# A gated cross-attention and mixture-of-experts block: the first shared expert in groups of 512 tokens, the ranking of tokens inside the experts' block

## The chip, the cores and the metric

One core of a Trainium2 chip runs the whole program in one launch. The metric is the device time in microseconds (us). Everything is float32; a product is made of three passes over operands that are split into a high and a low part ("hi", "lo", type fp32r), since one pass keeps too few digits.

## The reference, cut to what matters

```python
x = x + jnp.tanh(g_xattn[0]) * _L0_xattn_ref(_layernorm(x), ctx_2048, ...)
x = x + jnp.tanh(g_ffn[0]) * _L0_ffn_ref(_layernorm(x), ...)
...
h = _rmsnorm(x, norm_w); flat = h.reshape(-1, H)            # 4096 tokens, H = 1024
topk_w, topk_ids = lax.top_k(softmax(flat @ router_w.T), 4)  # 32 experts
gu = lax.ragged_dot(xs, w1, group_sizes)                     # xs: rows sorted by expert
ys = lax.ragged_dot(silu(g) * u, w2, group_sizes)
shared = silu(flat @ sg) * (flat @ su) @ sd
out = residual + routed + shared
```

## The kernel before, in words

4096 tokens are 32 tiles of 128 (TT). The program is a row of blocks, each of which starts when all engines have left the one before it: `project_queries`, `project_keys`, `attention`, `close_attention` (output product, both norms, the router's logits and top 4; names `c_...`), `rank_tokens` (`r_...`), `experts` (`e_...`).

`close_attention` makes one tile in a step. TensorE does 48 matmuls of the output product, then transposes h of the tile before (L1053) and makes the logits of the tile before that (L1062, L1064). ScalarE copies the transposed h out of PSUM as `ht_hi` (L923), VectorE makes `ht_lo`; there is one buffer for both, and `high_of_h` waits until the logits of the tile before have read it. VectorE's `close` makes the norms and h (L996). The stores of h and of the base rows are issued from ScalarE's queue.

`rank_tokens` counts, on VectorE, how many tokens each expert has and where each token goes in the sorted order. It is a chain in which each instruction waits for the one before (`link`). TensorE does five small matmuls in it. Beside it, SyncE loads the first part of the shared expert's weights (`opening_raw`, four buffers), ScalarE casts it (L1162) and GpSimd subtracts (L1145), one chunk of 128x1024 after another.

`experts` goes through 34 segments: the first half of the shared expert (32 tiles), 32 routed experts (145 tiles in this data), the second half of the shared expert (32 tiles). In a tile's step TensorE does 48 matmuls into `gu` with 128 tokens stationary and 512 columns of w1 moving, eight transposes of the next tile's rows (L1582), 24 matmuls of the second product of the tile before (`y_ps`), and four transposes of the activations (L1620). ScalarE and VectorE split `xt` and `at` into parts, the weights of the next segment too. GpSimd loads the rows of the tiles and, beside the first segment, writes the table of tokens (128 indirect transfers). SyncE's queue loads weights into the ring of four `raw` buffers, each after the low part of an earlier one is made, and in the first segment fills the unused rows of `y_rows`, one transfer waiting for the other (L1357). The three passes are in `three_passes`:

```python
    nc.tensor.matmul(out, a[0], b[0], start=first, stop=False)
    nc.tensor.matmul(out, a[1], b[0], start=False, stop=False)
    return nc.tensor.matmul(out, a[0], b[1], start=False, stop=last)
```

Of the kernel before, what the change touches and what calls it, by code (L numbers as in the profile page):

```python
# [50 lines left out]
class Tools:  # L51


# [9 lines left out]
    def sem(self, name):  # L63
        return self.ctx.enter_context(self.nc.semaphore(f"{self.stage}_{name}"))

# [4 lines left out]
def carry(eng, ticks):  # L70


    eng.sem_inc(ticks, 1)
# [67 lines left out]
def project_queries(nc, x, wq_t, bq_col, q_parts, context, ctx_t, wk_t, wv_t, later):  # L141

    with ExitStack() as ctx:
        t = Tools(nc, ctx, "q")
        ticks = t.sem("ticks")
        ident = t.sb("ident", [P, P], F32)
        w_high = t.sb("w_hi", [P, KC, DM], F32R)
        w_low = t.sb("w_lo", [P, KC, DM - 2 * P], F32R)
        w = [[w_high[:, :, m * P:(m + 1) * P] for m in range(KC)],
             [w_low[:, :, m * P:(m + 1) * P] for m in range(KC - 2)] + later.w_lo]  # L150
# [3 lines left out]
        xn = t.sb("xn", [P, 2, DM], F32)  # L154
# [16 lines left out]
        q_stored = t.sems("q_stored", 2)  # L171
# [6 lines left out]
        with nc.Block() as block:  # L178
# [71 lines left out]
            def _(dve):  # L250
                def norm(n, half, slot):
# [15 lines left out]
                    nc.vector.tensor_scalar(xn[:, slot, :], x_in[:, slot, :], mean_var[:, 0:1], rstd[:, :],  # L267
# [36 lines left out]
            def _(pe):  # L304
                pe.wait_ge(s_id, 2)

                def transpose_tile(n, tile):
                    pe.wait_ge(xn_ready, n + 1)
                    after(pe, tp_lo, n - 1)
                    for c in range(KC):  # L310
                        done = nc.tensor.transpose(tp[tile % 2][:, c, :], xn[:, tile % 2, c * P:(c + 1) * P],
                                                   ident[:, :])
# [23 lines left out]
class AttentionLoads:  # L336
# [4 lines left out]
    def __init__(self, nc, ctx, q_parts, k_parts, v_rows, mask_rows):  # L341
# [4 lines left out]
        self.w_lo = [self.qs_full[1][:, 2 * s:2 * s + 2, :].rearrange("p a (b f) -> p (a b) f", f=P) for s in range(2)]  # L346
        self.ks = [t.sb(f"ks{s}", [self.ROWS, SEQ], F32R) for s in range(2)]
        self.vs = [t.sb(f"vs{s}", [P, ST, HD], F32) for s in range(self.RING)]
        self.ms = t.sb("ms", [P, ST, SEQ], BF16)
        self.qk_in, self.v_in = t.sems("qk_in", 2), t.sems("v_in", self.RING)  # L350
# [16 lines left out]
    def values(self, sp, i, slot):  # L367

        sp.dma_start(self.vs[slot][:, :, :], self.vv[i]).then_inc(self.v_in[slot], 16)


def project_keys(nc, ctx_t, context, bk_col, bv_row, k_parts, v_rows, mask_s, mask_b, mask_rows, first):


    with ExitStack() as ctx:
# [6 lines left out]
        ct = [[t.sb(f"ct_hi{s}", [P, KC, SEQ], F32R), t.sb(f"ct_lo{s}", [P, KC, SEQ], F32R)] for s in range(2)]  # L382
# [14 lines left out]
        k_stored, v_stored = t.sems("k_stored", 2), t.sems("v_stored", 2)  # L397
        mask_in, mask_ready, mask_stored = t.sem("mask_in"), t.sem("mask_ready"), t.sem("mask_stored")
# [1299 lines left out]
```

## Time and profile before

| what | value |
|---|---|
| median of 3 runs | 5895.67 us (5888.12 to 5895.7) |
| the profiled execution | 5889.11 us, span 5887.6 us, granted clock 0.988 |
| PE busy | 5733.9 us (97%) |
| DVE, ACT, POOL busy | 2984.5, 2182.0, 1504.6 us |
| DMA | 803.68 MB, mean 137 GB/s |

PE is TensorE, PEld its weight loads, DVE VectorE, ACT ScalarE, POOL GpSimd, SP SyncE; a q behind a name is the engine's sequencer or queue. The time of an execution is its span and some 1.5 us around it.

### The profile page before, as it was taken

How to read it: one execution, taken by the hardware profiler on the slowest of the kernel's cores; microseconds unless marked ns; L12 is line 12 of the kernel's file. 1: busy time of each engine (PE TensorE's matmuls, PEld its weight loads, DVE VectorE, ACT ScalarE, POOL GpSimd, SP SyncE). 2: the span in 40 equal slices, each digit the busy share in tenths (PEclk: the TensorE clock that was granted, in tenths of full speed). 3: DMA queues.
4: the chain of work that ended last, by engine and by line, in shares of the span. 5: the costliest groups of instructions: out<-in, count | busy, mean ns of one | idle time of the engine just before them, and what ended most of it. 6: DMA issues, size and time to landing. Idle time of an engine off the chain costs nothing.

```text
span 5887.6 us, 95266 instructions
## 1 busy us (share of the span) xinstructions
PE 5733.9 (97%) x29977; PEld 4619.5 (78%) x29978; DVE 2984.5 (51%) x5176; ACT 2182.0 (37%) x4142; POOL 1504.6 (26%) x1944
## 2 busy tenths in 40 slices
PE   8999899999999959999999999999999999999998
PEld 7879666666678848888888888888888888888887
DVE  5433899999967762223333333333333333335545
ACT  2222899999922221112333333323233222321110
POOL 0012766666634432221000000000000000002322
PEclk9999999999999979999999999999999999999999
DMA  4345333333344434523444444434344334335655
GB/s 153 133 156 155 96 84 87 81 82 87 76 142 150 156 119 164 182 93 119 147 146 142 146 146 143 143 120 154 118 148 142 114 135 142 132 116 198 212 208 192
DMA packets 319724, 803.68 MB, mean 137 GB/s; under 512 B 68688, under 2 KB 112376, under 8 KB 318816
## 3 DMA queue, kind: packets, MB, share of 16 engines
q1 hardware_dynamic: 196032, 385.56, 21.1%
q0 software_dynamic: 65808, 223.14, 11.4%
q10 hardware_dynamic: 57744, 193.49, 8.6%
q8 instruction: 42, 0.69, 0.0%
q14 instruction: 98, 0.80, 0.0%
HBM read 595.83 MB, written 231.39 MB: 141 GB/s over the span
## 4 chain that ended last, share of the span: by engine, by line
PE 63%; DVE 0%; DMA 0%; ACT 0%; issue 0%; POOL 0%; ACTq 0%; DVEq 0%; POOLq 0%
PE e_gu L115 13%; PE e_gu L113 13%; PE e_gu L114 13%; PE e_y_ps L115 6%; PE e_y_ps L114 6%; PE e_y_ps L113 6%; PE e_xt_ps L1582 3%; PE e_at_ps L1620 2%; DVE e_y_out L1544 0%; DMA e_base<-base_rows 0%; DVE e_y_out L1535 0%; DVE e_xt_lo L128 0%; DVE e_act L1554 0%; ACT e_act L1482 0%; ACT e_xt_hi L1451 0%
## 5 line engine op out<-in xcount | busy, mean ns | idle before, releaser
L1554 DVE TENSOR_TENSOR e_act<-e_act,e_gu 128x512 f32<-128x512 f32 x209 | 143.5, 687 | 1385.1 <-ACT e_act L1482 1385.1
L629 POOL TENSOR_SCALAR a_sm<-a_sm,a_rsum 128x512 f32<-128x512 f32 x1024 | 690.9, 694 | 305.5 <-DVE a_rsum L714 305.4
L651 ACT ACTIVATE a_sm<-a_sm,a_least 128x512 f32<-128x512 f32 x1024 | 737.4, 744 | 21.6 <-issue 20.1
L1482 ACT ACTIVATE e_act<-e_gu 128x512 f32<-128x512 f32 x209 | 124.7, 597 | 1646.2 <-PE e_gu L115 1646.2
L708 DVE CUSTOM_DVE_ANT_0 a_sm<-a_s,first_ms 128x512 f32<-128x512 f32 x1024 | 686.3, 691 | 21.5 <-PE a_s L751 15.7
L113 PE MATMUL e_y_ps<-e_w_hi,e_at_hi 128*128 128x512 f32 x1672 | 669.8, 401 | 7.3 <-DVE e_at_lo L128 7.3
L113 PE MATMUL e_gu<-e_w_hi,e_xt_hi 128*128 128x512 f32 x1712 | 675.8, 395 | 0.0
L115 PE MATMUL e_gu<-e_w_lo,e_xt_hi 128*128 128x512 f32 x1712 | 667.7, 390 | 0.0
L114 PE MATMUL e_gu<-e_w_hi,e_xt_lo 128*128 128x512 f32 x1712 | 667.0, 390 | 0.0
L115 PE MATMUL e_y_ps<-e_w_lo,e_at_hi 128*128 128x512 f32 x1672 | 653.9, 391 | 0.0
L114 PE MATMUL e_y_ps<-e_w_hi,e_at_lo 128*128 128x512 f32 x1672 | 652.7, 390 | 0.0
L113 PE MATMUL e_gu<-opening_w_hi,e_xt_hi 128*128 128x512 f32 x1632 | 645.5, 396 | 1.9 <-DVE e_xt_lo L128 1.9
L115 PE MATMUL e_gu<-opening_w_lo,e_xt_hi 128*128 128x512 f32 x1632 | 637.5, 391 | 0.0
L114 PE MATMUL e_gu<-opening_w_hi,e_xt_lo 128*128 128x512 f32 x1632 | 636.8, 390 | 0.0
L762 PE MATMUL a_tp<-a_ident,a_sm 128*128 128x128 f32 x4096 | 617.8, 273 | 13.4 <-POOL a_sm L629 7.7
L1404 POOL COPY e_index<-e_tokens 128x1 int32 x145 | 36.4, 251 | 2249.8 <-PE e_xt_ps L1582 2249.8
L762 PEld LDWEIGHTS a_tp<-a_ident,a_sm 128*128 128x128 f32 x4096 | 509.8, 140 | 96.1 <-POOL a_sm L629 11.6
L751 PE MATMUL a_s<-first_ks,first_qs 97*128 97x512 f32 x1024 | 501.6, 492 | 7.0 <-POOL a_ident L122 6.2
L115 PEld LDWEIGHTS e_gu<-e_w_lo,e_xt_hi 128*128 128x128 f32 x1712 | 321.3, 188 | 67.7
L114 PEld LDWEIGHTS e_gu<-e_w_hi,e_xt_lo 128*128 128x128 f32 x1712 | 321.8, 188 | 64.0
L751 PEld LDWEIGHTS a_s<-first_ks,first_qs 97*128 97x128 f32 x1024 | 194.8, 190 | 225.4 <-DVE a_least L708 210.4
L113 PEld LDWEIGHTS e_gu<-e_w_hi,e_xt_hi 128*128 128x128 f32 x1712 | 321.6, 188 | 63.6
(214 smaller groups left out, 10309.8 us busy)
## 6 DMA issues: line engine op xcount, KB each, us to landing
opening_raw<-in_w SPq DMA_DIRECT2D x408, 512.0 KB, 4.9
y_rows<-e_y_out ACTq DMA_DIRECT2D x145, 512.0 KB, 2.6
first_qs<-q_parts SPq DMA_DIRECT2D x192, 256.0 KB
q_parts<-first_qs POOLq DMA_DIRECT2D x64, 512.0 KB, 2.9
opening_x<-h_rows POOLq DMA_DIRECT2D x64, 512.0 KB, 5.1
e_base<-base_rows ACTq DMA_DIRECT2D x64, 512.0 KB, 6.4
y_rows<-h_rows SPq DMA_DIRECT2D x48, 512.0 KB, 4.6
q_x_in<-in_x SPq DMA_DIRECT2D x32, 512.0 KB, 3.5
```

Of the source, the lines that this page charges most:

```text
L113: nc.tensor.matmul(out, a[0], b[0], start=first, stop=False)
L114: nc.tensor.matmul(out, a[1], b[0], start=False, stop=False)
L115: return nc.tensor.matmul(out, a[0], b[1], start=False, stop=last)
L629: nc.gpsimd.tensor_scalar(sm[r][:, n, :], sm[r][:, n, :], rsum[:, r, n:n + 1], 1.0, ALU.mult, ALU.mult).then_inc(p_norm, 1)
L651: nc.scalar.activation(sm[r][:, n, :], sm[r][:, n, :], ACT.Exp, bias=least[:, r, n:n + 1], scale=-1.0, accum_out=total[:, r, n:n + 1]).the ...
L708: nc.vector.tensor_tensor_reduce(out=sm[r][:, n, :], in0=s1[BANK[r * ST + n]][:, :], in1=ms[:, n, :], scale=-SCALE, scalar=3.0e38, op0=ALU ...
L751: nc.tensor.matmul(s1[BANK[q]][:, :], qs[slot % 2][:, r, n * P:(n + 1) * P], ks[slot % 2][:, :], start=True, stop=True).then_inc(s1_ready, 1)
L762: done = nc.tensor.transpose(tp[kt // 2][:, kt % 2, n * P:(n + 1) * P], sm[r][:, n, kt * P:(kt + 1) * P], ident[:, :])
L1482: nc.scalar.activation(act_sb[:, :], gu[:, 0, :], ACT.Silu).then_inc(silu_ready, 1)
L1554: nc.vector.tensor_tensor(act_sb[:, :], act_sb[:, :], gu[:, 1, :], ALU.mult).then_inc(act_ready, 1)
L1582: done = nc.tensor.transpose(xt_ps[:, c, :], x[:, c * P:(c + 1) * P], ident[:, :])
L1620: done = nc.tensor.transpose(at_ps[:, c, :], act_sb[:, c * P:(c + 1) * P], ident[:, :])
```

## The change

1. `close_attention` also stores both parts of the transposed h of every tile in `h_cols` (two transfers of 512 KB in a step, on ScalarE's queue, behind the second square root); `high_of_h` waits for them. At its end the weights of the first shared half are cast and subtracted, into the buffers of `w` (now `w0`), which the output product has left.
2. `rank_tokens` is gone as a block. Its instructions are on VectorE inside the first group of the first segment, in four pieces and a last one; the one-hot matrix is made again for each choice.
3. The first segment is eight groups of four tiles. w1 is stationary (128 columns), and 512 tokens of `h_cols` move, as four runs of 128. Nothing is transposed. The second product is as before, with `xt_ps` and `y_ps` as its two PSUM buffers. SyncE loads the high parts of a group into two buffers and the low parts into one, and issues 11 filling transfers in a row in each of six groups.
4. The first routed expert begins with nothing in flight: its rows are gathered once 31 results are out, and ScalarE and VectorE wait until all base rows are stored. The low parts of its weights share their memory with the groups' buffers.
5. The identity is made once for all blocks; the first values of attention are loaded inside `attention`; some semaphores last for the whole program.

```diff
+                sp.wait_ge(ht_stored, 32 * ST)
+                early.group(sp, 0, 0)
+                early.group_low(sp, 0)
+                for c in range(early.PARTS):
+                    after(sp, early.w_lo, c - (early.RING - 1))
...
                 def step(i, half, slot, last):
                     if not last:
                         add_bias(i + 1, half + slot, 1 - slot)
+                    if last:
+                        for c in range(3):
+                            low_of_weights(c)
...
                 def high_of_h(i):
                     act.wait_ge(ht_ready, i + 1)
                     after(act, lg_ready, i)
+                    after(act, ht_stored, i * 32)
...
+                def first_product(i, slot, m, u, fresh):
+                    for c in range(KC):
+                        if fresh:
+                            pe.wait_ge(w_lo, c + 1)
+                        cols = slice(u * FF + m * P, u * FF + (m + 1) * P)
+                        done = three_passes(nc, gu[:, u, :].rearrange("p (k t) -> p k t", k=ST),
+                                            [part[:, c, cols] for part in w1[0]],
+                                            [g_hi[slot][:, :, c, :], g_lo[:, :, c, :]], c == 0, c == KC - 1)
+                    done.then_inc(u_ready if u else g_ready, 1)
...
+                def group(i, half, slot, last):
+                    opening = isinstance(i, int) and i == 0
+                    pe.wait_ge(early.high_in[slot], half * 16 + 16)
+                    pe.wait_ge(early.low_in, i * 16 + 16)
+                    for m in range(FC):
+                        after(pe, g_silu, i * FC + m)
+                        first_product(i, slot, m, 0, opening and m == 0)
+                        after(pe, g_act, i * FC + m)
+                        first_product(i, slot, m, 1, False)
+                        if opening and m == 1:
+                            ranks()
...
+                    for k in range(ST):
+                        after(pe, gy_out, i * ST + (k - 1))
...
+                                done = three_passes(nc, y_pair[k % 2][:, cols],
+                                                    [part[:, c, k * P:(k + 1) * P] for part in at_g],
+                                                    [part[:, c, cols] for part in w2], c == 0, c == FC - 1)
...
+                act.wait_ge(gb_stored, TT * 16)
+                act.wait_ge(g_alo, GROUPS_OF_4 * FC)
+                act.wait_ge(s_fill, (GROUPS_OF_4 - 2) * FILL * 16)
                 high_of_x(0)
```

ScalarE at the last tile of `close_attention`, up to its first rows in the next block. Before (L945 and L949 are the square roots, L923 copies the transposed h):

```order
L945 ACTIVATE c_small<-c_small 128x1
L947 ACTIVATE c_zsq,c_small<-c_z 128x1024
L949 ACTIVATE c_small<-c_small 128x1
L929 DMA h_rows<-c_h 128x1024
L930 DMA base_rows<-c_base 128x1024
L923 CAST c_ht_hi<-c_tp 128x1024
L864 UNCONDITIONAL_BRANCH
L1156 UNCONDITIONAL_BRANCH
L1159 ACT_TABLE_LOAD
L1159 ACTIVATE r_ex<-r_ex 128x128
L1162 CAST opening_w_hi<-opening_raw 128x1024 x8
```

The same place now (L962 casts the first shared weights, L956 stores the transposed h, L943 copies it):

```order
L943 CAST c_ht_hi<-c_tp 128x1024
L962 CAST w_hi<-early_raw 128x1024 x4
L980 ACTIVATE c_small<-c_small 128x1
L982 ACTIVATE c_zsq,c_small<-c_z 128x1024
L984 ACTIVATE c_small<-c_small 128x1
L956 DMA h_cols<-c_ht_hi 128x1024
L956 DMA h_cols<-c_ht_lo 128x1024
L962 CAST w_hi<-early_raw 128x1024
L949 DMA h_rows<-c_h 128x1024
L950 DMA base_rows<-c_base 128x1024
L962 CAST w_hi<-early_raw 128x1024
L943 CAST c_ht_hi<-c_tp 128x1024
```

Four of the eight casts stand ahead of the last tile's first square root, two behind it, and two behind the last copy of transposed h. GpSimd's subtractions at the same place, now (L918 makes the base row, L923 subtracts):

```order
L906 TENSOR_TENSOR c_xb<-c_x_in,c_bo_wide 128x1024
L918 TENSOR_TENSOR c_base<-c_x,c_gated_z 128x1024
L923 TENSOR_TENSOR w_lo<-early_raw,w_hi 128x1024 x3
L918 TENSOR_TENSOR c_base<-c_x,c_gated_z 128x1024
L923 TENSOR_TENSOR w_lo<-early_raw,w_hi 128x1024 x5
L866 UNCONDITIONAL_BRANCH
```

Three subtractions stand ahead of the last base row and five behind it; before, all eight were in the block of the ranking. VectorE in the first group, from the second result of the activations (L1640) to the third; `early_raw` is the memory in which the ranking keeps its tables:

```order
L1595 TENSOR_SCALAR early_raw<-early_raw 128x32
L1596 TENSOR_TENSOR early_raw<-e_xt_ps,early_raw 128x1024
L1553 TENSOR_TENSOR early_raw<-kept_expert,e_iota_e 128x1024
L1602 TENSOR_TENSOR early_raw<-early_raw 128x1024
L1603 TENSOR_REDUCE early_raw<-early_raw 128x32
L1640 TENSOR_TENSOR e_act<-e_act,e_gu 128x512
L133 TENSOR_TENSOR e_w_lo<-e_act,e_w_lo 128x512
```

These are the end of the third piece of the ranking and the activations behind it; the ranking's instructions stand ahead of an activation that TensorE waits for.

## Rows read from the trace of the kernel before

**Rows 1.** Waits of PE: engine, line, waited for, us in total, times, longest.
```profile
PE r_rank L1251 <- DVE r_sums L1193: 31.8, 1, 31.8
```

**Rows 2.** Timeline of PE, first tile of the experts: start, duration, engine, line, operation.
```profile
2165.74 0.80 PE L113 MATMUL e_gu<-opening_w_hi,e_xt_hi 128*128 128x512 f32 x1 [1.40 <-DVE e_xt_lo L128]
...
2179.42 1.03 PE L1582 MATMUL e_xt_ps<-e_ident,opening_x 128*128 128x128 f32 x8
...
2182.19 0.50 PE L113 MATMUL e_gu<-opening_w_hi,e_xt_hi 128*128 128x512 f32 x1 [0.55 <-DVE e_xt_lo L128]
```

**Rows 3.** Timeline of PE, one later tile of the first shared segment.
```profile
2317.07 1.03 PE L1582 MATMUL e_xt_ps<-e_ident,opening_x 128*128 128x128 f32 x8
2317.86 0.48 PE L113 MATMUL e_y_ps<-e_w_hi,e_at_hi 128*128 128x512 f32 x1
...
2323.40 0.60 PE L1620 MATMUL e_at_ps<-e_ident,e_act 128*128 128x128 f32 x4
2323.76 0.48 PE L113 MATMUL e_gu<-opening_w_hi,e_xt_hi 128*128 128x512 f32 x1
...
2325.92 0.39 PE L113 MATMUL e_gu<-opening_w_hi,e_xt_hi 128*128 128x512 f32 x1
...
2334.53 0.39 PE L115 MATMUL e_gu<-opening_w_lo,e_xt_hi 128*128 128x512 f32 x1
2334.76 1.03 PE L1582 MATMUL e_xt_ps<-e_ident,opening_x 128*128 128x128 f32 x8
```

**Rows 4.** Timeline of PE, the first product of the first routed expert.
```profile
2730.71 0.48 PE L113 MATMUL e_gu<-e_w_hi,e_xt_hi 128*128 128x512 f32 x1
```

**Rows 5.** Timeline of DVE, the ranking.
```profile
2111.48 4.42 DVE L1179 TENSOR_TENSOR r_hot<-kept_expert,r_iota_e 128x4096 bf16<-128x4096 f32 x1 [1.37 <-POOL r_before L1141]
...
2126.68 2.20 DVE L1192 COPY r_sums<-r_sums 128x32 bf16<-128x32 bf16 x1
...
2136.75 0.20 DVE L1192 COPY r_sums<-r_sums 128x128 bf16<-128x128 bf16 x1
...
2148.18 5.00 DVE L1222 TENSOR_TENSOR r_pick<-r_hot,r_place 128x1024 f32<-128x1024 bf16 x4
2153.22 4.42 DVE L1223 TENSOR_REDUCE r_slot_f<-r_pick 128x128 f32<-128x4096 f32 x1
```

**Rows 6.** Timelines of ACT and of POOL, end of close_attention and the ranking.
```profile
2086.23 1.01 ACT L923 CAST c_ht_hi<-c_tp 128x1024 fp32r<-128x1024 f32 x1 [6.67 <-PE c_lg L1064]
2090.28 0.20 ACT L945 ACTIVATE c_small<-c_small 128x1 f32<-128x1 f32 x1 [3.04 <-DVE c_small L980]
...
2102.37 1.01 ACT L923 CAST c_ht_hi<-c_tp 128x1024 fp32r<-128x1024 f32 x1 [9.24 <-PE c_tp L1053]
...
2092.39 2.34 POOL L907 TENSOR_TENSOR c_base<-c_x,c_gated_z 128x1024 f32<-128x1024 f32 x1 [11.18 <-DVE c_gated_z L987]
...
2114.45 21.73 POOL L1145 TENSOR_TENSOR opening_w_lo<-opening_raw,opening_w_hi 128x1024 fp32r<-128x1024 f32 x8 [3.09 <-ACT opening_w_hi L1162]
```

**Rows 7.** Windows: stretch, us, busy (instructions) by engine, clock, DMA share, GB/s.
```profile
1662.00:2083.00 421.00, 417.71 (x2189) 355.93 (x2188) 326.59 (x572) 111.33 (x185) 173.23 (x62) 1.00 0.41 150
```

**Rows 8.** Groups of instructions by line: busy, mean ns, idle before.
```profile
L128 DVE TENSOR_TENSOR e_w_lo<-opening_raw,e_w_hi 128x1024 fp32r<-128x1024 f32 x272 | 319.7, 1222 | 90.1 <-ACT e_w_hi L1445 88.9
L1445 ACT CAST e_w_hi<-opening_raw 128x1024 fp32r<-128x1024 f32 x272 | 270.4, 1048 | 93.9 <-DMA opening_raw<-in_w 72.0 <-issue 19.6 <-DVE e_y_out L1535 2.3
L128 DVE TENSOR_TENSOR e_xt_lo<-e_xt_ps,e_xt_hi 128x512 fp32r<-128x512 f32 x418 | 268.0, 683 | 3.1 <-ACT e_xt_hi L1451 3.1
```

**Rows 9.** DMA issues: KB each, median us to landing (the last in 5320 to 5870).
```profile
opening_raw<-in_w SPq DMA_DIRECT2D x408, 512.0 KB, 4.9
h_rows<-c_h ACTq DMA_DIRECT2D x32, 512.0 KB, 2.7
context_first<-in_ctx_t SPq DMA_DIRECT2D x4, 2048.0 KB, 13.6
e_base<-base_rows ACTq DMA_DIRECT2D x31, 512.0 KB, 8.0
```

More of the change, by code:

```diff
@@ L51 @@
 class Tools:
+    whole = None
     def __init__(self, nc, ctx, stage):
@@ L64, in sem, with lasting @@
         return self.ctx.enter_context(self.nc.semaphore(f"{self.stage}_{name}"))
+    def lasting(self, name, n):
+        return [self.whole.enter_context(self.nc.semaphore(f"{self.stage}_{name}{i}")) for i in range(n)]
     def sems(self, name, n):
@@ L145, in project_queries @@
         ticks = t.sem("ticks")
[L146 to L150, printed above, removed]
+        ident = kept.ident
+        w = [[part[:, :, m * P:(m + 1) * P] for m in range(KC)] for part in w0]
         w_raw = t.sb("w_raw", [P, 2, KC, P], F32)
@@ L422, in _ @@
                 sp.wait_ge(k_stored[0], 16)
-                for s in range(2):
-                    sp.wait_ge(v_stored[s], 16 * ST // 2)
                 for i in range(2):
                     first.queries_and_keys(sp, i, 0, i)
-                    first.values(sp, i, i)
             @block.gpsimd
@@ L601, in load_values @@
                     carry(sp, ticks)
-                    first.values(sp, i, slot % RING)
+                    sp.dma_start(vs[slot % RING][:, :, :], first.vv[i]).then_inc(v_in[slot % RING], 16)
+                for i in range(2):
+                    load_values(i, i)
                 def load_weights(c):
@@ L943, in step @@
                         high_of_h(i - 1)
+                    if last:
+                        for c in range(4):
+                            high_of_weights(c)
                     act.wait_ge(s_var, i + 1)
@@ L1315, in routed @@
             def routed(e, slot, kind_before):
-                begin = bound(eng, e - ROUTED_0)
+                begin = 0 if isinstance(e, int) and e == ROUTED_0 else bound(eng, e - ROUTED_0)
                 end = bound(eng, e - ROUTED_0 + 1)
@@ L1321, in routed @@
                 close_segment(e, slot)
-            shared(0, "shared", None, 0)
-            routed(1, 1, "shared")
+            eng.wait_ge(s_ranked, 1)
+            routed(1, 1, None)
             routed(2, 0, "routed")
@@ L1409, in _ @@
                         .then_inc(x_in, 16)
+                gather_x(0)
+                with pool.Fori(1, first) as t:
+                    gather_x(t)
                 def gather(n):
@@ L1470, in store @@
                     carry(act, ticks)
-                    dst = {"shared": bv, "routed": yv, "last": outv}[kind][t - TT if kind == "routed" else n]
+                    dst = yv[t] if kind == "routed" else outv[n]
                     act.dma_start(dst, y_out[:, :]).then_inc(y_stored, 16)
@@ new lines, in choices_of_tokens @@
+                def choices_of_tokens():
+                    link(nc.vector.tensor_tensor(ex[:, :, :], kept.top[:, :, 0:TOPK],
+                                                 kept.top[:, :, 0:1].to_broadcast([P, TT, TOPK]), ALU.subtract))
+                    dve.wait_ge(s_c, 3)
+                    for k in range(TOPK):
+                        hot_of(k)
+                        link(nc.vector.tensor_copy(taken, hot) if k == 0 else
+                             nc.vector.tensor_tensor(taken, taken, hot, ALU.add))
@@ L1549, in _ @@
+                for c in range(KC, PARTS):
+                    split(0, 0, c)
+                in_pairs(dve, GROUPS_OF_4, group)
+                dve.wait_ge(gb_stored, TT * 16)
                 dve.sem_inc(y_right, 1)
@@ new lines, in ranks @@
+                def ranks():
+                    at, done_at = at_v["sums"]
+                    pe.wait_ge(s_c, 3)
+                    pe.wait_ge(s_v, done_at)
+                    for u in range(2):
+                        tiles_of = slice(u * TT // 2, (u + 1) * TT // 2)
+                        nc.tensor.matmul(rank[:, tiles_of, :], ones[:, :], sums[:, at, tiles_of, :], start=True,
+                                         stop=False)
+                        nc.tensor.matmul(rank[:, tiles_of, :], ahead[:, :], taken[:, tiles_of, :], start=False,
+                                         stop=True)
+                    nc.tensor.matmul(total, ones[:, :], sums[:, at, TT, :], start=True, stop=True).then_inc(s_p, 1)
```

526 lines of the change are left out of this document (309 added, 217 removed).

## The prediction

> **What bounds the kernel now.** I read the page first, for the share of each engine: TensorE is busy in nearly the whole span, so time can only be won where it does nothing or where it does work that is not a product. The list of TensorE's waits then shows the first: the longest wait of the program is 31.8 us, on the ranking [rows 1], and the timeline shows TensorE without a large product until 2165.74 [rows 2]. Up to 2083 close_attention keeps it full [rows 7]; behind that stand only the last transposes and logits. The timeline of one tile shows the second [rows 3]: transposes of the rows take 2317.86 - 2317.07 = 0.79 us and those of the activations 0.36 us of a tile that repeats every 2334.76 - 2317.07 = 17.69 us. In between, matmuls follow each other every (2334.53 - 2325.92) / 38 = 0.2266 us. No wait stands in such a tile; the other engines are far from it. The reader is to see that the first shared segment is TensorE's alone, and that the gap ahead of it is VectorE's.
>
> **The gap ahead of the experts.** Before, the first product of the experts starts at 2165.74 [rows 2]. Now it starts when close_attention is left. What ends last there is GpSimd's row of eight subtractions, which took 21.73 us in the ranking's block [rows 6]. The first can start when ScalarE has copied the transposed h (2086.23 + 1.0) and cast one chunk (1.05, [rows 6, 8]): 2088.3. With the base row between them (2.34) that is 2088.3 + 21.7 + 2.3 = 2112.3 if GpSimd never waits. It does wait: the last two casts stand behind ScalarE's copy of the last transposed h, which was at 2102.37 and comes later now. Four casts now stand ahead of the last tile's first square root, which was at 2090.28; they end at 2087.24 + 4 x 1.05 = 2091.4 and make it 1.2 us later, and the loads of two tiles' worth of group data beside the stores about 1.5. Then the copy is at 2105, its low part 2 us later, the stores are issued, casts seven and eight end near 2110.5, and two subtractions later it is 2116. Leaving the block and starting the next takes under 2 us, so the first product is at 2118. Gain: 2165.7 - 2118 = **47.7 us**. Bounds: 2113 (GpSimd never waits) to 2126 (each of the eight a microsecond longer).
>
> There is a contention in this that speaks against the change. In the ranking, a VectorE copy of 32 elements took 2.20 us while GpSimd subtracted, and a copy of 128 elements 0.20 us once it had stopped, at 2136.2 [rows 5, 6]. Now the subtractions stand beside VectorE's closing of the last tile. The Trainium skill (SBUF — State Buffer, "Who interferes with whom") says that VectorE and GpSimd share a pair of SBUF ports as an exclusive lock, and that a VectorE copy in a fast mode or an operation with two SBUF inputs blocks on it. By that rule the ranking gets faster where GpSimd rests, and the tail of close_attention slower; the trace's 2.20 against 0.20 agrees with it. Without it the ranking's pieces would keep their old price, which is the third rival.
>
> **The ranking in the first group.** TensorE needs 48 x 0.2266 = 10.9 us for each of four pieces, and VectorE owes it two operations in each, 0.7 us each with a copy of ScalarE between them: some 2.3 us. The pieces: one-hot 4.42 / 4 = 1.1 us, product with the places 1.25 and reduction 1.1 for each choice [rows 5]. The fourth piece, three choices, is the longest: 10.4 us. With 2.3 it is 12.7, against 10.9; the excess of 1.8 is taken up by TensorE's first three quarters (4.1 us) of the second product, which don't need the last activation. I take 0.5 us of stall, and 1.2 us for the five small matmuls. GpSimd does nothing in that group, as it waits for the ranks.
>
> **The eight groups.** A group has 4 x 72 = 288 matmuls as before, and no transpose: 8 x 288 x 0.2266 = 522.1 us. The first product starts at the low clock: the first tile's 48 took 2179.42 - 2165.74 = 13.68 us against 11.0 in the later tile, so 2.7 us more, before and after alike [rows 2, 3]. So TensorE is done with the last second product at 522.1 + 2.7 + 1.2 + 0.5 = 526.5 us.
>
> **The start of the first routed expert.** The fourth of the last four results goes through VectorE (some 1.3 us, as other operations of 128x1024), then its fourth subtraction of weights (1.2), which frees a buffer of the ring; the load of the eighth chunk lands 4.9 us later at most, then a cast (1.05), a subtraction (1.2), and the low parts of the rows (2 x 0.7), with 0.1 or so between steps [rows 8, 9]: 10.9 us in which TensorE has only 0.8 us of transposes. The gather of the rows and the storing of the base rows are quicker. The first product is again at the low clock after such an idle time (2.7), and the first tile has no second product to cover the activations: 2182.19 - 2179.42 = 2.77 us instead of 1.15, so 1.6 more [rows 2, 3]. Sum 15.2 us. Bounds 9 (the chunk lands sooner, the clock stays) and 20.
>
> Before, the same work is 2730.7 - 2165.7 = 565.0 us to the first product of the routed experts [rows 4], and 5.5 for the last tile's second product, which came behind that [rows 3]: 570.5. Now it is 526.5 + 15.2 = 541.7. Gain: **28.8 us**.
>
> **What is hidden.** In close_attention TensorE is busy for 417.7 of 421 us [rows 7], in steps of 421 / 31 = 13.6 us. Two more transfers of 512 KB a step leave ScalarE behind the second square root. The first one is 4.05 us behind the copy of transposed h [rows 6], the second about 2.8 later, so 6.7 us are left to the next copy, which waits for the transfers. One such transfer lands in 2.7 us [rows 9], two in a row in about 4. So they cost nothing, at 150 GB/s plus 1 MB in 13.6 us, some 227 GB/s. VectorE's own chain fills nearly all of the step, so each microsecond by which they were late would be one of the step: this is the first rival. In the groups the low parts (2 MB) have four second products, 21.8 us, to land; 2 MB took 13.6 us [rows 9]. The high parts and the 11 fillings have a whole group, 65 us. A second product takes 5.5 us and has two PSUM buffers, so a result may be written 5.5 - 1.3 = 4.2 us late; the store ahead of it leaves 1.4 us behind its own product and so has 5.5 - 1.4 + 4.2 = 8.3 us before TensorE notices. The identity (under 1 us) and the later load of values, needed a head's step later, I count as nothing. The routed segments and the last one keep their instructions.
>
> **Sum.** 47.7 + 28.8 = 76.5 us. The profiled execution took 5889.1 us, so this one would take 5812.6. That execution is 6.6 us under the median of the runs shown, two of three of which are at 5895.7; against the median it is 5819.2. I forecast **5819**. With the bounds of the gap (-5, +8), of the start of the routed experts (-6, +5) and up to 2 us of waiting in each group it goes from 5801 (which also takes the lower basis) to 5848.
>
> **The rivals.** First, the column stores are late in close_attention. For it: VectorE has no slack there. Against: the margin of 2 to 3 us. At the 8.0 us that a transfer of 512 KB took at 204 GB/s in the last segment [rows 9] the step is 1.4 us longer, 30 times: 42 us, gain 34, time 5861. Second, the low parts are late: behind stores and beside fillings they take twice 13.6 us, 5.4 us past the window, in seven groups: 38 us, time 5857. Against it: the fillings stand behind them in the queue. Third, the ranking is not hidden: at the prices that its middle had beside GpSimd (2.2 us for a copy that else takes 0.2, [rows 5]) the first pieces are 5 to 8 us longer and the fourth too, TensorE waits some 13 us, time 5832. Fourth, on the other side, slower than before: the moving operand, four runs of 128 in steps of 4 KB instead of one run of 512, streams more slowly. No row shows such an operand. It decides from 76.5 / 1536 first-product matmuls = 50 ns each on; at half the rate it costs 0.2266 x 1536 = 348 us, less the gain 76.5: 6167. The Trainium skill (SBUF — State Buffer, "Specifications (TRN2)") says that SBUF is read in lines of 16 bytes and that full bandwidth wants at least two accesses in each; by it, runs of 512 bytes cost nothing. No run here shows it yet. That is why I give this one little.
>
> **How the numbers follow.** My forecast has 0.68, the ranking not hidden 0.10, late column stores 0.09, late low parts 0.08, the slow moving operand 0.03; 0.02 are left for losses that add up to nothing gained. 0.2% (11.8 us) is about what a measurement of this kernel can tell from no change. All but the last two are faster by more than that: 0.95 faster, 0.02 the same, 0.03 slower. The range of eight in ten reaches from my lower bound to the second rival: 5800 to 5860.
>
> **What would show it.** Right: first expert product at 2113 to 2126; eight groups of 65.3 us, the first 4 to 5 longer; matmuls 0.2266 us apart in the first products; one wait of TensorE of about 10 us ahead of the first routed expert and none above 1 us between the groups; a step of 13.6 us in close_attention. Wrong: ScalarE waiting for h_cols ahead of its copy of transposed h, TensorE waiting for h_cols at a group's start or for the activations in the first group, or matmuls with other distances.

## The result: 8.4 us in place of 76.5, and the profile after

The changed kernel takes 5883.59 us (median of 16 runs, 5877.56 to 5888.52), the kernel before 5892.01 us on the same chip (16 runs, 5886.58 to 5898.28). The ratio is 0.9983 with a 95% interval of 0.9977 to 0.999: 0.17% faster, inside the 0.2% that I called no change. The profiled execution took 5886.95 us, span 5885.4. The forecast of 5819 us was wrong, and so was its range.

The change's profile, TensorE's longest waits from 2100 to 2740 us (columns: total, times, longest):

```profile
PE e_y_ps L118 <- DVE e_y_out L1651: 46.5, 7, 7.8
PE c_lg L1105 <- DVE c_top_i L1056: 14.6, 1, 14.6
PE e_gu L118 <- DVE e_xt_lo L133: 6.6, 2, 6.0
...
PE e_xt_ps L118 <- DVE e_w_lo L133: 1.3, 1, 1.3
```

The second line is the end of close_attention, where the same wait was 10.7 us before; the third is the start of the routed experts.

The 31.8 us for the ranking [rows 1] are gone. In their place stands a wait that the prediction put at nothing: seven times, once in each group but the last, TensorE waits ahead of the fourth second product for VectorE to have written the second result. The change's timeline of TensorE has the points that answer to [rows 2, 4]: the experts' first product, the wait in group 1, the first transposes and the first product of the routed experts:

```profile
2122.26 0.76 PE L118 MATMUL e_gu<-early_w_hi,w_hi 128*128 128x512 f32 x1 [4.16 <-PEq L866]
...
2266.34 0.80 PE L118 MATMUL e_y_ps<-e_w_hi,e_w_lo 128*128 128x512 f32 x1 [7.83 <-DVE e_y_out L1651]
...
2715.89 1.94 PE L1696 MATMUL e_xt_ps<-kept_ident,e_x 128*128 128x128 f32 x8 [3.18 <-DMA e_x<-h_rows,e_index]
2723.85 0.80 PE L118 MATMUL e_gu<-early_w_hi,e_xt_hi 128*128 128x512 f32 x1 [6.01 <-DVE e_xt_lo L133]
```

The first product comes 2165.74 - 2122.26 = 43.5 us earlier than before. But the groups, from there to the last second product (2715.89 - 3.18), take 590.5 us where I had 526.5. What VectorE waits for shows its timeline in group 1 of the change:

```profile
2247.81 1.28 DVE L1651 SCALAR_TENSOR_TENSOR e_y_out<-e_xt_ps,kept_gate,e_x 128x1024 f32<-128x1024 f32 x1 [3.23 <-PE e_xt_ps L120]
2265.00 1.28 DVE L1651 SCALAR_TENSOR_TENSOR e_y_out<-e_y_ps,kept_gate,e_base 128x1024 f32<-128x1024 f32 x1 [15.90 <-DMA base_rows<-e_y_out]
2274.48 1.28 DVE L1651 SCALAR_TENSOR_TENSOR e_y_out<-e_xt_ps,kept_gate,e_x 128x1024 f32<-128x1024 f32 x1 [8.20 <-PE e_y_ps L120]
2279.53 1.28 DVE L1651 SCALAR_TENSOR_TENSOR e_y_out<-e_y_ps,kept_gate,e_base 128x1024 f32<-128x1024 f32 x1 [3.77 <-DMA base_rows<-e_y_out]
```

There is one result buffer. The first result is stored from it (issued at 2249.20), and the second may be written only when that store has landed, 15.6 us later; its product had been done since 2253.1. Until it is written its PSUM buffer is not free, and that is the buffer of the fourth product. What is in the DMA engines meanwhile, in the change's windows over a stretch of first products, one of second products, and the same two once more, then the last group's second products (columns: busy us and instructions by engine, granted clock, DMA share, GB/s):

```profile
2199.00:2242.00 43.00, 43.00 (x191) 35.62 (x190) 5.42 (x7) 4.26 (x7) 23.34 (x32) 1.00 0.16 50
2242.00:2275.00 33.00, 25.17 (x101) 20.25 (x100) 4.47 (x5) 0.62 (x1) 10.32 (x14) 0.84 0.97 347
2275.00:2318.00 43.00, 43.00 (x192) 35.61 (x191) 6.18 (x8) 4.26 (x7) 22.76 (x33) 1.00 0.19 64
2318.00:2350.00 32.00, 24.43 (x99) 19.71 (x98) 3.95 (x5) 0.62 (x1) 11.29 (x15) 0.89 0.97 347
...
2690.00:2713.00 23.00, 22.72 (x101) 18.47 (x99) 8.73 (x9) 4.73 (x5) 2.01 (x2) 1.00 0.53 182
```

The engines are 97% full at 347 GB/s while the second products run, and at 16 to 19% in the first products. Where a group has no fillings and loads of groups (the last), nothing waits. The change's DMA issues in the window 2242 to 2275 (bytes each, median us to landing):

```profile
y_rows<-h_rows SPq DMA_DIRECT2D x11, 512.0 KB, 14.6
early_w_hi<-h_cols SPq DMA_DIRECT2D x1, 2048.0 KB, 7.5
e_w_lo<-h_cols SPq DMA_DIRECT2D x1, 2048.0 KB, 26.8
base_rows<-e_y_out ACTq DMA_DIRECT2D x2, 512.0 KB, 11.7
e_x<-base_rows ACTq DMA_DIRECT2D x1, 512.0 KB, 20.4
e_base<-base_rows ACTq DMA_DIRECT2D x1, 512.0 KB, 10.9
```

(The buffer called early_w_hi holds the low part here, and e_w_lo the next group's high part.) As the first products end, SyncE sends the low part, 11 fillings and the next high part one behind the other: 2 + 5.8 + 2 MB. The low part, the one that is urgent, is there in 7.5 us. The stores and loads of the results, on ScalarE's queue, share the engines with the rest. While the first store is out, the two queues (q1 is SyncE's, q10 ScalarE's) moved this between 2253 and 2263 (columns: packets, MB, share of the engines):

```profile
q1 hardware_dynamic: 167, 2.72, 83.2%
q10 hardware_dynamic: 157, 0.59, 18.0%
```

The two queues get nearly the same number of packets and very unequal bytes; the last section says why.

The end of close_attention lost something too. ScalarE there, in the change:

```profile
2062.73 1.02 ACT L943 CAST c_ht_hi<-c_tp 128x1024 fp32r<-128x1024 f32 x1 [6.61 <-DMA h_cols<-c_ht_lo]
```

### The profile page after: what moved, and what is told of

Its sections match the earlier page's. It is cut to its first block, busy times and chain, and to the rows that moved or that the text cites. A ratio compares the mean times of both kernels' runs of the same rounds, so it can differ in the third digit from the quotient of the medians.

```text
span 5885.4 us, 93320 instructions
## 1 busy us (share of the span) xinstructions
PE 5715.7 (97%) x29592; PEld 4591.7 (78%) x29594; DVE 2946.2 (50%) x5123; ACT 2150.7 (37%) x4078; POOL 1484.8 (25%) x1906
## 4 chain that ended last, share of the span: by engine, by line
PE 61%; DMA 2%; DVE 1%; issue 0%; ACT 0%; DVEq 0%; ACTq 0%; SPq 0%
PE e_gu L118 13%; PE e_gu L120 13%; PE e_gu L119 13%; PE e_y_ps L118 6%; PE e_y_ps L120 6%; PE e_y_ps L119 6%; PE e_xt_ps L1696 3%; DMA base_rows<-e_y_out 2%; PE e_at_ps L1784 1%; DVE e_y_out L1651 0%; PE e_xt_ps L120 0%; PE e_xt_ps L118 0%; PE e_xt_ps L119 0%; DVE e_y_out L1539 0%; DMA early_raw<-in_w 0%
## 5 line engine op out<-in xcount | busy, mean ns | idle before, releaser
L118 PE MATMUL e_gu<-early_w_hi,e_xt_hi 128*128 128x512 f32 x1712 | 678.5, 396 | 6.6 <-DVE e_xt_lo L133 6.6
L119 PE MATMUL e_gu<-early_w_hi,e_xt_lo 128*128 128x512 f32 x1712 | 667.4, 390 | 0.0
L756 PE MATMUL a_tp<-kept_ident,a_sm 128*128 128x128 f32 x4096 | 617.4, 273 | 13.1 <-POOL a_sm L623 7.2
L756 PEld LDWEIGHTS a_tp<-kept_ident,a_sm 128*128 128x128 f32 x4096 | 509.3, 140 | 96.2 <-POOL a_sm L623 11.4
L119 PE MATMUL e_y_ps<-e_w_hi,e_at_lo 128*128 128x512 f32 x1416 | 551.6, 390 | 0.0
L118 PE MATMUL e_gu<-w_hi,e_xt_hi 128*128 128x512 f32 x1120 | 443.2, 396 | 0.0
L120 PE MATMUL e_gu<-w_lo,e_xt_hi 128*128 128x512 f32 x1120 | 437.1, 390 | 0.0
L119 PE MATMUL e_gu<-w_hi,e_xt_lo 128*128 128x512 f32 x1120 | 436.1, 389 | 0.0
L118 PEld LDWEIGHTS e_gu<-early_w_hi,e_xt_hi 128*128 128x128 f32 x1712 | 322.1, 188 | 70.9 <-DVE e_xt_lo L133 7.2
L119 PEld LDWEIGHTS e_gu<-early_w_hi,e_xt_lo 128*128 128x128 f32 x1712 | 322.5, 188 | 64.5
```

The lines of the kernel that those rows point to most:

```text
L756: done = nc.tensor.transpose(tp[kt // 2][:, kt % 2, n * P:(n + 1) * P], sm[r][:, n, kt * P:(kt + 1) * P], ident[:, :])
```

## The experiments

My theory (A): the results' stores are late because everything that SyncE sends is sent as the second products begin, and the single result buffer passes that on to TensorE. Against it stood that the urgent low part alone holds the store (B), that the delay is a fixed latency (C), or that the base loads are as late as the stores (D). All times below are medians of the runs of one chip, beside the kernel before on it. Diffs are against the changed kernel where nothing else is said.

### fills_moved

```diff
+   wait u_ready: the first upper half of group i-1 done
+   for k in range(FILL): sp.dma_start(yv[...], hv[0])
    wait u_ready: first products of group i-1 done
    early.group_low(sp, i)
-   for k in range(FILL): sp.dma_start(yv[...], hv[0])
```

> The change's kernel with the 11 fillings of a group issued during the next group's first products, behind its first upper half, and no longer during the second products. Theory A (the store of a result stands in the DMA engines behind everything that is issued as a group's second products begin, and the single result buffer hands that delay to TensorE): the fillings are 5.8 of the 9.8 MB issued there, so 4 MB stay (low part and high part), as in group 0, where the wait before the fourth second product was 3.7 us: waits of 3 to 4 us in groups 1 to 6 in place of 6.0 to 7.8, some 21 us less in all, 5862. Rival B (the first store, issued together with the low part, is held by that part alone, and the fillings lie behind it): waits unchanged at 6 to 8 us and a time within 5 us of the change's 5884. Rival C (the delay is a fixed latency of store and base load with one buffer, whatever else is moved): also unchanged, and unchanged in low_only as well.

Measured: 5834.74 us (before 5890.67), ratio 0.9905 (0.989 to 0.992). The waits of TensorE, 2100 to 2740 us, fell from 46.5 us in seven to:

```profile
PE e_y_ps L118 <- DVE e_y_out L1653: 6.6, 5, 4.0
```

Nearly all of it went, more than A had expected: 4.05 us stay in group 0, whose transfers were not changed, and 0.2 to 1.3 in four others, with low and high parts still sent together. Rivals B and C fall: with the low part at its old place and the latency of the queue as it was, the wait is gone. The fillings were the cause in groups 1 to 6. But A, which counts bytes alone, had 3 to 4 us of wait left there, and it had group 0 wrong: its first store competes with the four raw chunks and the next high part, sent at 2178.5 to 2181.1, and the low part went at 2169.7, so 6 MB were sent there in all and not 4 or, as highs_moved's expectation has it, 8. What A left out is the size of the packets. In this run, between 2253 and 2255, with a high part (SyncE) and a store (ScalarE) in the engines and no filling:

```profile
q1 hardware_dynamic: 109, 0.43, 52.8%
q10 hardware_dynamic: 115, 0.41, 49.6%
```

Here the two queues have equal packets and equal bytes.

### low_only and low_only_again

```diff
    sp.wait_ge(s_ranked, 1)
+   sp.wait_ge(u_ready, FC + 1)
    load(1, range(RING))
...
-   wait u_ready: first products of group i-2 done
+   wait u_ready: the first upper half of group i-1 done
    early.group(sp, i, i % 2)          # high part
+   for k in range(FILL): ...
    wait u_ready: first products of group i-1 done
    early.group_low(sp, i)
-   for k in range(FILL): ...
```

> As fills_moved, and the high part of the next group and the four raw chunks of the first routed expert's weights also go out during the first products; during the second products only the low part (2 MB) and the results' own traffic move. Theory A: 2 MB at the 347 GB/s of these stretches are 6 us, over before the second result is due, so the waits fall to under 1.5 us in every group, and the gain over the change is 7 waits and 7 clock restarts, 46.5 + 7 x 2.4 less some 8: about 5829. Rival B (the low part holds the first store): 5 to 8 us of wait stay in each of groups 0 to 6, 5870 to 5885. Rival C: waits as in the change, 5884.

Measured: 5818.38 us (before 5890.67), ratio 0.9877 (0.9862 to 0.9892). No wait for a result is left. Its windows of the second, first and second products of groups 1 and 2:

```profile
2240.00:2262.00 22.00, 22.00 (x99) 18.22 (x98) 5.17 (x6) 0.62 (x1) 10.89 (x15) 1.00 0.66 238
2262.00:2305.00 43.00, 43.00 (x192) 35.59 (x191) 5.24 (x7) 4.26 (x7) 18.54 (x26) 1.00 0.60 209
2305.00:2327.00 22.00, 22.00 (x99) 18.22 (x98) 5.34 (x6) 0.62 (x1) 11.83 (x17) 1.00 0.67 239
```

The same bytes now move at 0.60 to 0.67 of the engines throughout, TensorE is busy in every microsecond at the full granted clock, and the window 2239 to 2262 has stores that land in 2.9 us:

```profile
early_w_hi<-h_cols SPq DMA_DIRECT2D x1, 2048.0 KB, 7.8
base_rows<-e_y_out ACTq DMA_DIRECT2D x3, 512.0 KB, 2.9
```

From its first product (2125.07) to the last second product (2656.25 - 3.20) it is 528.0 us, against 526.5 predicted and 590.5 in the change. The difference of the two, 62.5 us, is 46.5 us of waits and 16.0 us behind them: after each wait the product starts at the lower clock, 0.80 us for its first matmul and a granted clock of 0.84 to 0.89 over the window, some 2.3 us a time.

Run again beside all_together, as its base:

> low_only once more, on the chip of all_together: the same within 3 us, 5818, so that the other kernel's difference from it is taken from one chip.

Measured: 5823.04 us (before 5890.70), ratio 0.9887 (0.9872 to 0.9903). That is more than the 3 us expected. So 5 us between two series of one kernel is what these medians can differ by; what that is made of stands in the last section.

### highs_moved

low_only's edit without that of fills_moved: high parts and raw chunks go in the first products, the fillings stay.

> The change's kernel with only the high part of the next group and the four raw chunks of the first routed expert's weights moved to the first products; the 11 fillings stay behind the low part, in the second products. It is the other half of low_only: fillings moved alone gave 55.9 us less than the kernel before. Theory A (what counts is how many bytes are queued as the second products begin, and the fillings are 5.8 of 9.8 MB): 7.8 MB stay queued in groups 1 to 6, 22 us at 347 GB/s, longer than the second products, so the waits stay at 5 to 8 us there and only group 0 (2 MB in place of 8) loses its 3.7: 5870 to 5882. Rival G (the last 2 MB matter as much as any, since the engines' queues overflow only at the end): the gain would be half of low_only's or more, 5855 or less.

Measured: 5879.07 us (before 5894.84), ratio 0.9976 (0.9967 to 0.9986). TensorE's waits:

```profile
PE e_y_ps L118 <- DVE e_y_out L1652: 39.6, 6, 7.1
```

Group 0's went; the six others fell from 42.8 to 39.6 us together. What is moved away behind the fillings changes little; rival G falls.

### two_results

Every transfer is sent when the change sends it, but results go by turns into two buffers. The second is the fourth chunk of the raw ring, so that chunk of the first routed expert's weights is loaded at the end of the last group.

```diff
+   out_pair = [y_out[:, :], raw[:, RING - 1, :]]
+   out_done = [gb_stored, base_in]
-   after(dve, gb_stored, i * (ST * 16) + k * 16)
+   after(dve, out_done[u], i * (ST // 2 * 16) + (k - u + 1) // 2 * 16)
-   load(1, range(RING))
+   load(1, range(RING - 1))
```

> The change's kernel with two result buffers, used in turn (the second is the fourth chunk of the raw ring; that chunk of the first routed expert's weights is loaded at the end of the last group instead), all transfers issued when they were. Theory A: a store has two results' time (11.3 us) and more to land; the longest took 15.9 us from issue, so the second result no longer waits for the first store, the third waits some 4 us for it without TensorE noticing, and the waits before the fourth second product go: 5826 (5822 to 5840). Rival D (the base rows of the third and fourth result, loaded on the same queue, 9.7 and 12.6 us to land, are as late as the stores): the wait moves to the base load, 2 to 6 us of the 7 stay per group, 5845 to 5875.

Measured: 5857.35 us (before 5890.67), ratio 0.9937 (0.9924 to 0.9951). Rival D was right. VectorE's results in its group 1:

```profile
2251.78 1.28 DVE L1660 SCALAR_TENSOR_TENSOR early_raw<-e_y_ps,kept_gate,e_base 128x1024 f32<-128x1024 f32 x1 [4.16 <-PE e_y_ps L120]
2268.72 1.28 DVE L1660 SCALAR_TENSOR_TENSOR e_y_out<-e_xt_ps,kept_gate,e_x 128x1024 f32<-128x1024 f32 x1 [15.66 <-DMA e_x<-base_rows]
```

The second result is on time, and the third waits 15.66 us for its base rows. TensorE has no wait in the second products any more. It meets the delay in the next group: ScalarE's stream has the fourth store ahead of the first activation, the store waits for the fourth result, and TensorE's second piece of first products waits for the activation, 19.7 us in six times:

```profile
PE e_gu L118 <- ACT e_act L1460: 19.7, 6, 4.3
```

So the buffer only decides where the delay comes out. low_only, which takes the traffic away and keeps the single buffer, is 39 us better.

### spread and low_columns

spread loads group 0's parts in eight pieces in the third batch of close_attention; low_columns is low_only with that and with the first four raw chunks one by one in the fourth batch.

```diff
-   sp.wait_ge(ht_stored, 32 * ST)
-   early.group(sp, 0, 0)
-   early.group_low(sp, 0)
+   for k in range(ST): load(2, [k]); early.piece(sp, k)     # a quarter of both parts
+   for k in range(ST): load(3, [k]); load_weights(k)        # low_columns alone
```

> The change's kernel with the first group's high and low parts loaded in eight pieces of 512 KB, two behind each tile's loads of the third batch in close_attention, in place of 4 MB at once behind the last tile's loads. Theory E (the store of the columns of tile 29, 21 us to landing in the change's trace, stands behind that 4 MB and the four raw chunks; ScalarE's copy waits 6.6 us for it, and TensorE loses 3.9 and 4 us and clock in the last three tiles): the close_attention stage ends 6 to 8 us earlier, 5877. Rival F (the four raw chunks and the column stores themselves make the delay; the 4 MB only add to it): a gain of under 3 us, 5881 to 5886. If the pieces delay the loads of their own tiles, TensorE waits in the third batch and the gain is given back there.

Measured: 5880.39 us (before 5890.67), ratio 0.9981 (0.9972 to 0.999): no gain over the change that these runs can tell. Theory E missed: ScalarE still waited 5.8 us for the columns' store, with only the raw chunks in front of it.

> low_only with the end of close_attention cleared as well: the first group's parts in eight pieces in the third batch, and the four first raw chunks of the first shared expert's weights one by one in the fourth batch, so that behind the last tile's loads only the stores of that tile are in the DMA engines. In spread the pieces alone moved the wait of ScalarE for the store of the columns only from 6.6 to 5.8 us, with 2 MB of raw chunks still issued at once. Theory E2 (any 2 MB issued at once hold a store of columns by 6 us): the wait goes, TensorE's waits of 3.8 us and the clock behind it go, 6 to 8 us less than low_only: 5811. Rival F2 (the last tiles are late through DVE and POOL at the end of the stage whatever the transfers are): same as low_only, 5818 within 2.

Measured: 5810.90 us (before 5894.84), ratio 0.986 (0.9845 to 0.9875). E2 held: in the window 2046 to 2075 the stores of the columns land in 2.7 and 3.5 us (6.7 and 9.0 in the change), as before it [rows 9], TensorE's waits for c_h are gone, and its first product of the experts starts at:

```profile
2116.31 0.77 PE L118 MATMUL e_gu<-early_w_hi,w_hi 128*128 128x512 f32 x1 [4.09 <-PEq L866]
```

Starts in the other executions with the change's end were at 2121.7 to 2127.7. By the medians the gain over low_only is 7.5 us, against 5818.38 of another series; against 5823.04 it is 12.

### low_gather

low_only, with the last group's third result taking its base rows from the low half of the transposed tile, so that x is free for the gather after the first result.

```diff
-   pool.wait_ge(gy_out, TT - 1)
+   pool.wait_ge(gy_out, TT - 3)
    for k in range(ST):                     # TensorE, last group
+       if last and k == ST - 1:
+           pe.wait_ge(gy_out, TT - 1); transpose_x(0)
```

> low_only with the first routed tile prepared earlier: the base rows of the last group's third result go into the low half of the transposed tile, so the gather of the first routed tile can start 11 us earlier; its transposes run between the last group's third and fourth second products, and the copies beside the fourth. In low_only TensorE waits 3.2 us for the gather and 5.8 us for the copies, and the next 13 us run at the lower clock (about 2.7 lost). Theory: those 11.7 us go, against some 2.6 us for the wait for the third result and the transposes ahead of the fourth product (1.0 us were paid before as well): 8 to 10 us less than low_only, 5809. Rival H (the splits of the first routed expert's weights, four of them behind the fourth result on ScalarE and DVE, end then at the same time as before): the first product starts as early but waits for its fourth to eighth chunk, and 4 to 6 us of it are given back, 5813 to 5816.

Measured: 5813.47 us (before 5894.84), ratio 0.9866 (0.9851 to 0.9881). In its trace TensorE waits 1.57 us for the third result and not at all at the first product of the routed experts:

```profile
2650.77 1.10 PE L1701 MATMUL e_xt_ps<-kept_ident,e_x 128*128 128x128 f32 x8 [1.57 <-DVE e_y_out L1656]
...
2657.17 0.39 PE L118 MATMUL e_gu<-early_w_hi,e_xt_hi 128*128 128x512 f32 x1
```

The profiled executions differ by 5817.5 - 5808.9 = 8.6 us in span, as the theory had it. The medians, 5 us apart and from two series, can't tell 8 to 10 from rival H's 2 to 5; but the wait that H needs is not in the trace.

### ranking_ahead

low_only with the ranking back in front of the first group.

```diff
    # VectorE
+   choices_of_tokens(); counts_up_to_tokens(); places_of_experts()
+   for k in range(TOPK): slots_of_choice(k)
+   entries_and_weights()
    in_pairs(dve, GROUPS_OF_4, group)       # without them
    # TensorE
+   ranks()
+   pe.wait_ge(s_ranked, 1)
    in_pairs(pe, GROUPS_OF_4, group)
```

> low_only with the ranking of tokens ahead of the first group again, in the same block: TensorE waits until the last of it. It prices the ranking's move by itself. DVE's pieces add up to some 38 us, the rank products to 1.5 us, and DVE starts on them 5 us after TensorE could start its first product; TensorE's first 40 matmuls are at the lower clock in both. Theory: 38 + 5 + 1.5 less the 1.3 us that TensorE waited in group 0 and the 1.5 us of rank products that it had between its first products: 40 to 46 us more than low_only, 5861. Rival: DVE's work for group 0 had slowed the ranking, so alone it is much shorter, 25 to 30 us more, 5846.

Measured: 5863.03 us (before 5894.84), ratio 0.9951 (0.9937 to 0.9965). TensorE waits twice:

```profile
PE e_xt_ps L1723 <- DVE early_raw L1573: 24.5, 1, 24.5
PE e_gu L118 <- DVEq L1622: 24.4, 1, 24.4
```

The move of the ranking is worth 40 to 45 us by itself (5863.03 against 5818.38 and 5823.04), more than half of what low_only gains over the kernel before. (In the change's trace 13 matmuls run at the lower clock at the start, not the 40 of the expectation.)

### all_together

low_columns and low_gather in one kernel.

> Transfers out of the second products (low_only), the end of close_attention cleared (low_columns) and the early first routed tile (low_gather) in one kernel. Theory: the three act at different places (groups, 2050 to 2126 us, 2650 to 2665 us) and add up: low_columns' trace began its first product 8.8 us ahead of low_only's, low_gather's second routed tile came 9.7 us earlier after the first product than low_only's, so 17 to 19 us below low_only by the traces, 5800 (5797 to 5806). Rival: one of them is given back before the last shared expert, through the scatter of numbers on POOL or the results' stores, and only one gain stays, 5808 to 5812.

Measured: 5806.61 us (5798.3 to 5809.32; before 5890.70), ratio 0.9851 (0.9838 to 0.9865), 16.4 us under low_only on the same chip. That is just above the 5797 to 5806 expected and below the rival's 5808 to 5812: the gains of low_columns and low_gather add up, or nearly. This is the fastest version, 84 us under the kernel before.

## Why the prediction was wrong

**The step that failed** is in "What is hidden": "The high parts and the 11 fillings have a whole group, 65 us", and beside it the store that has "8.3 us before TensorE notices". I asked of each transfer whether it lands before it is needed. That was right for every one of them: no load of a group was ever waited for. I did not ask what each would hold up. The margin was well worked out: 15.6 us of landing less 8.3 is 7.3, and the waits of groups 1 to 5 are 6.8 to 7.8 us. But I set the landing at 2.7 to 8.0 us [rows 9] and it was 15.6, because I put 9.8 MB into a stretch of 22 us in thought as if it were spread over 65. The rows that I had said what the engines take: 2 MB in 13.6 us [rows 9] is 154 GB/s; 9.8 MB in 22 us would be 450. And the bytes were not all of it: behind fillings a store moves at less than a fifth of the engines' rate (0.59 of 3.31 MB from 2253 to 2263), where beside equal packets it has half.

**The second rival** named the fillings and saw them the wrong way round. It had the low parts late behind stores and fillings; what happened is stores late among the fillings, the low part being there in 7.5 us. Its price was 38 us; the groups lost 64.

**The clock** was left out of the rivals' prices: a wait of 7 us costs 9.3, because the granted clock falls in it. [Rows 2, 3] had that price, 2.7 us for one restart.

**The gap ahead of the experts**: 2118 predicted, 2122.26 measured, within my bounds. What was missing is the 4 MB of group 0's parts and the 2 MB of raw chunks sent from 2048 to 2055, behind which the store of tile 29's columns, sent at 2051.5, let ScalarE go on only at 2062.7, 11 us later (the 21 us in the expectation of spread belong to one of the loads of 2 MB). That is the first rival, at one tile and not at thirty; the steps of 13.6 us before it were kept with 226 to 238 GB/s in the engines. Without these transfers (low_columns) the product starts at 2116.31; GpSimd's lock, below, is in both.

GpSimd's lock showed as the prediction said: beside its subtractions VectorE's two operations on z took 2.11 and 2.72 us in the last tile, and 0.81 and 0.75 in the tile before, without them. That is 3.3 us, which the sum had not priced:

```profile
2097.27 2.11 DVE L1028 TENSOR_SCALAR c_z<-c_x,c_mean_var,c_small 128x1024 f32<-128x1024 f32 x1
2099.41 2.72 DVE L1031 TENSOR_SCALAR c_gated_z<-c_z,kept_gate 128x1024 f32<-128x1024 f32 x1
```

```profile
2094.17 7.41 POOL L923 TENSOR_TENSOR w_lo<-early_raw,w_hi 128x1024 fp32r<-128x1024 f32 x3 [8.53 <-ACT w_hi L962]
```

These rows are of the change's timelines of VectorE and GpSimd. It is the rule of the Trainium skill (SBUF — State Buffer, "Who interferes with whom"), and the trace agrees.

**The ranking** is hidden as forecast: one wait of 1.3 us where I had 0.5. In group 0 the pieces took 1.23, 1.23 and 1.22 us (1.1, 1.25 and 1.1 predicted), a copy of 1024 elements 0.43. **The moving operand** of four separate runs streams at the old distance: first products of 43.52 us for 192 matmuls, 0.2267 each; the fourth rival is out, and the Trainium skill's rule on lines of 16 bytes (SBUF — State Buffer, "Specifications (TRN2)") agrees with that number. **The start of the routed experts**: 11.1 us idle, 10.9 predicted (the terms named there add to 11.05 before the steps between them), and by the path forecast: ScalarE's fourth cast waits 2.17 us for a raw chunk, VectorE's last subtraction follows it, then the rows' low parts.

The sum of the steps closes. In the change the first product is 4.3 us late, the groups 64.0 us long and the rest 0.2: 68.5 us of the 76.5, so 8.0 should be left, and 8.4 were measured. With the failed step repaired (low_only) the time is 5818.38 and 5823.04; the number forecast was that of a kernel that had not been written. Even there it is in part luck: the gain on the same chip is 72.3 and 67.7 us and not 76.5, since the first product is at 2125.07 in low_only's trace, and the kernel before has 5890.7 in both series where the forecast started from 5895.67.

## What to carry to other kernels

A transfer has two times: when it is needed, and when it is in the way. Before a bulk transfer is counted as hidden, add up the bytes that are sent at its trigger, divide by what the engines move, look at how large their packets are beside those of the others, and look at which short stores and loads, with a single buffer behind them, are sent in that time; then hang the bulk ones on a trigger in a stretch where the engines are idle. A second buffer without that moves the delay on to the next transfer of the chain.

## What the runs showed of the hardware

Transfers sent from two engines' queues delay each other heavily: a store of 512 KB from ScalarE's queue lands in 2.9 us where the only load of SyncE's queue is the 2 MB that land about as it is sent (low_only), and in 15.6 us where 9.8 MB are queued there (the change). The Trainium skill (DMA: Bandwidth & Descriptors, "Issuing engines are not separate DMA queues") says that DMAs of different engines end up on the same 16 DMA engines and interleave; the trace agrees. The shares are unequal: of the 11.45 MB in the window 2242 to 2275, 9.50 were SyncE's queue's and 1.93 ScalarE's. The same page ("Queues, rings and completion order") says that each DMA engine takes turns between the queues it has work for, packet by packet. The trace agrees, packets being those that the profile counts: between 2253 and 2263 the two queues got 167 and 157 of them. But the packets are not equal. A filling goes in 32 packets, 16 small ones and 16 of 32 KB: fills_moved's window 2205 to 2238, where SyncE's queue has the 11 fillings and nothing else, counts 352 packets and 5.77 MB for it, and 177 of the window's packets are of 8 KB or more. A store of 512 KB goes in 144, 16 small ones and 128 of 4 KB (ScalarE's queue has 576 packets and 2.10 MB, four transfers, in the change's window 2199 to 2242). So in turns a store beside fillings gets less than a fifth of the bytes, 59 GB/s, by which 512 KB take an estimated 9 us; beside the loads, whose packets are of 4 KB as well, it gets half. The rest of the 15.6 us is mostly the first 4 us (2249.2 to 2253), in which none of its packets moved and SyncE's queue moved 1.64 MB; why they start so late, no run here separates. Nor does a run send the fillings in smaller packets at the old place: the part of the packet size is read from the traces, while that moving the fillings away ends the wait is shown by fills_moved.

The routed tiles repeat at one of two distances, and an execution keeps one of them throughout: 17.69 to 17.70 us in the profiled executions of the kernel before and of low_only, 17.73 in those of the change, two_results and all_together, with the granted clock at full speed and no wait in either. TensorE's timeline of two tiles of the change, and of two of low_only:

```profile
3814.87 1.03 PE L1696 MATMUL e_xt_ps<-kept_ident,e_x 128*128 128x128 f32 x8
...
3832.60 1.03 PE L1696 MATMUL e_xt_ps<-kept_ident,e_x 128*128 128x128 f32 x8
```

```profile
3804.63 1.03 PE L1697 MATMUL e_xt_ps<-kept_ident,e_x 128*128 128x128 f32 x8
...
3822.33 1.03 PE L1697 MATMUL e_xt_ps<-kept_ident,e_x 128*128 128x128 f32 x8
```

Over 177 tiles that is some 7 us. It is why the change's profiled execution is only 2.2 us shorter than that of before, and it fits the spread of the runs of one kernel: of the 16 of the kernel before beside the change, eight lie at 5886.58 to 5888.35, eight at 5895.67 to 5898.28, and none between. The median of 5892.01 stands in that gap, so differences of a few us between medians of different series say little. What sets it stayed open.
